# Writing the sixteen rows of each slot of the stacked q and k tiles six partitions apart

## The edit

The destination of each of the six transfers of a block becomes every sixth partition, beginning at the slot's number, in place of 16 neighbouring ones. `QS` and `KS` are laid out alike, so that the matmuls sum the same 96 products in another order of rows. `len(slots)` is 6 and `DH` is 16; the rows from 96 on stay where they are, and so does every other instruction.

```diff
                         for slot, part in enumerate(slots):
-                            sp.dma_start(dst[slot * DH:(slot + 1) * DH, t, f * 8:(f + 1) * 8, :],
+                            sp.dma_start(dst[slot:len(slots) * DH:len(slots), t, f * 8:(f + 1) * 8, :],
                                          parts[:, n % 2, part, :]).then_inc(stacked[n % 2], 16)
```

## The program it belongs to

```python
qkv = x @ qkv_w.T
q, k, v = jnp.split(qkv, 3, axis=-1)
q = q.reshape(B, S, H, Dh).transpose(0, 2, 1, 3)
kh = k.reshape(B, S, H, Dh).transpose(0, 2, 1, 3)
...
scores = jnp.einsum('bhqd,bhkd->bhqk', q, kh) / jnp.sqrt(jnp.float32(D))
...
scores = jnp.where(allowed_pos[None, None], scores, NEG)
...
scores = jnp.where(causal[None, None], -jnp.inf, scores)
p = jax.nn.softmax(scores, axis=-1)
out = jnp.einsum('bhqk,bhkd->bhqd', p, vh)
```

## The kernel as it stood

| What | Value |
|---|---|
| Time, median of 3 | 1830.3 us (1825.84 to 1830.6) |
| The profiled execution's own time, its span | 1828.05 us, 1826.4 us |
| Mean granted TensorE clock | 0.944 |
| Busy: TensorE matmul, VectorE, ScalarE, GpSimd | 89%, 51%, 52%, 21% of the span |
| Chain that ended last: TensorE, DMA, SyncE's queue | 68%, 7%, 5% |
| of it: transfers into QS, transfers into KS, their issue (L965) | 3%, 3%, 5% |
| Transfers `QS<-U`, `KS<-U` | 96 each of 128 KB; median 6.2 and 5.8 us from issue to landing |

### Its profile

The page is one execution under the profiler, slowest core; times in us unless marked ns, Lnnn a source line. Parts: engine busy times, 40 slices in busy tenths (PEclk is TensorE's granted clock), DMA queues, the critical chain, the costliest instruction groups (busy, mean ns, idle before and its releaser), DMA issues.

```text
span 1826.4 us, 27127 instructions
## 1 busy us (share of the span) xinstructions
PE 1628.3 (89%) x9754; PEld 1111.5 (61%) x9754; DVE 937.8 (51%) x1974; ACT 944.8 (52%) x2632; POOL 392.3 (21%) x565
## 2 busy tenths in 40 slices
PE   7765689999689999998679999997789999999996
PEld 5553344577457656666457566765556565778875
DVE  3553468625455675435345765444555666334432
ACT  3542146766345555655236655755345566555542
POOL 2012000224112112233012211332011221224322
PEclk9886789999889999999889999998899999999998
DMA  6355620002560010104530000026410000010000
GB/s 207 149 232 136 77 28 2 1 1 44 55 74 15 4 34 4 64 26 61 59 36 4 29 20 4 19 75 76 57 21 5 19 27 4 4 69 16 4 6 9
DMA packets 52081, 81.28 MB, mean 45 GB/s; under 512 B 8579, under 2 KB 45560, under 8 KB 49136
## 3 DMA queue, kind: packets, MB, share of 16 engines
q1 hardware_dynamic: 51952, 79.60, 20.5%
HBM read 33.53 MB, written 20.55 MB: 30 GB/s over the span
## 4 chain that ended last, share of the span: by engine, by line
PE 68%; DMA 7%; SPq 5%; DVE 5%; ACT 4%; issue 2%; POOL 0%; DVEq 0%; ACTq 0%
PE bank L1022 28%; PE bank L1081 8%; PE bank L1066 7%; PE bank L1048 6%; PE bank L1155 5%; SPq L965 5%; PE bank L1138 4%; PE bank L1128 3%; DMA QS<-U 3%; DMA KS<-U 3%; DVE mxp L1336 2%; PE bank L1111 2%; PE bank L1017 2%; PE bank L1069 2%; ACT prob L1251 1%
## 5 line engine op out<-in xcount | busy, mean ns | idle before, releaser
L1213 ACT ACTIVATE U<-bank 128x512 f32<-128x512 f32 x576 | 324.9, 605 | 178.8 <-PE bank L1069 69.4
L1336 DVE TENSOR_REDUCE mxp<-bank 128x1 f32<-128x512 f32 (+3 forms) x608 | 364.8, 654 | 101.8 <-PE bank L1050 81.5
L1251 ACT ACTIVATE prob<-bank,neg 128x77 f32<-128x77 f32 x1024 | 248.0, 339 | 120.3 <-DVE neg L1364 117.8
L1004 POOL TENSOR_TENSOR prob<-prob,rec 128x616 f32<-128x616 f32 x128 | 156.2, 1222 | 598.7 <-DVE rec L1374 598.0
L1048 PE MATMUL bank<-KS,QS 97*128 97x512 bf16 (+3 forms) x768 | 228.1, 349 | 44.3 <-DMA KS<-U 24.4
L1066 PE MATMUL bank<-QS,KS 99*128 99x512 bf16 (+3 forms) x768 | 218.5, 333 | 30.4 <-ACT U L1213 18.9
L1301 DVE TENSOR_TENSOR cur<-bank,cur 128x256 f32<-128x256 f32 x128 | 54.1, 423 | 309.9 <-PE bank L1022 309.6
L1364 DVE TENSOR_REDUCE neg<-bank 128x4 f32<-128x308 f32 x256 | 120.0, 471 | 143.7 <-PE bank L1022 141.2
L1048 PEld LDWEIGHTS bank<-KS,QS 97*128 97x128 bf16 x768 | 75.1, 102 | 164.9 <-DVE mxp L1336 86.0
L1022 PE MATMUL bank<-A,x4T 128*128 128x308 f32 x512 | 160.0, 438 | 2.5 <-ACT prob L1251 2.5
L987 POOL TENSOR_SCALAR norms<-norms 128x1 f32<-128x1 f32 x120 | 27.7, 231 | 603.6 <-DVE norms L1285 602.8
(11 more groups left out here) (165 smaller groups left out, 2421.7 us busy)
## 6 DMA issues: line engine op xcount, KB each, us to landing
QS<-U SPq DMA_DIRECT2D x96, 128.0 KB, 6.2
KS<-U SPq DMA_DIRECT2D x96, 128.0 KB, 5.8
scr_VW<-c_VW SPq DMA_DIRECT2D x4, 1280.0 KB
VW<-scr_VW SPq DMA_DIRECT2D x4, 1280.0 KB, 5.9
scr_A<-c_A SPq DMA_DIRECT2D x4, 1232.0 KB
A<-scr_A SPq DMA_DIRECT2D x4, 1232.0 KB
out_y<-cur SPq DMA_DIRECT2D x32, 128.0 KB, 1.7
U<-in_x SPq DMA_DIRECT2D x24, 128.0 KB, 2.0
```

The source lines that it names most:

```text
L1004: pool.tensor_tensor(x, x, rec16[:, k, i * half:(i + 1) * half].unsqueeze(2).broadcast_to([P, half, M]), ALU.mult).then_inc(signal, 1)
L1213: act.activation(probs[:, k % 2, i % 4, :], have(act, name, b, t, i)[:], ACT.Exp).then_inc(signal, 1)
L1251: last = act.activation(prob[k][:, h * M:(h + 1) * M], o[:, r * M:(r + 1) * M], ACT.Exp, bias=neg16[:, k, h:h + 1])
L1336: dve.reduce_max(mxp[:, t % 2, part, hd:hd + per, y], o[:, 0:per * w].rearrange("p (h n) -> p h n", h=per), AX.X).then_inc(signal, 1)
```

## On the chip

New time over old: 0.957, so faster.

The kernel takes 1750.05 us (median of 4, 1748.85 to 1752.06) where before it took 1828.27 in the runs beside it: a ratio of 0.957, with a 95% interval of 0.955 to 0.959, 78 us less. The instructions and their order are the same on every engine. The profiled execution took 1752.06 us, its span is 1750.3.

The account below looks back on a forecast made before the run. The prediction took TensorE to wait on late q and k landings. Sixteen sets at 6.2 us gave a 99 us ceiling; two thirds, 65 us, better clock included, led from 1830 us to 1765 us, range 1730 to 1815.

Parts of the forecast that it names:

- That these landings bound the stage: In each half batch, q's transfers gate the double buffer's refill, k's the first score matmul; TensorE idles 110.4 us in four stretches.
- That neighbours share write paths: Transfers to 16 neighbouring partitions take over 1.2 us per 128 KB, against 0.6 us more when written to all 128.
- The strongest rival: SBUF to SBUF copies in 1 KB pieces cost 1.2 us wherever written; time stays at 1830 us; within 0.3% 0.16.
- The saving of each set: For each set of twelve q or k transfers, the last lands 2.0 us after issue, not 8.23: 6.2 us less.
- What of the ceiling comes through: Of 99 us for 16 sets, two thirds, 65 us, was counted, as some sets lie behind other TensorE work.
- TensorE's side of the gain: Winnable TensorE idle is 110.4 us for all reasons; a better clock was included in the 65 us.

## Review

### Why the prediction was right, and where its sum was short

The kernel became 78 us faster (1828.27 to 1750.05 us, ratio 0.957, interval 0.955 to 0.959) because the copies of the split q and k into sixteen neighbouring partitions had been held up on the write side: those sixteen share few write paths. Spread, a copy of 128 KB lands 2.4 us after its issue, where it took 6.2 (q) and 5.8 (k), medians of 96 each.

- **That these landings bound the stage.** Right. With only q's copies spread the kernel took 1792.71 us, with only k's 1788.12, against 1827.69: 35.0 and 39.6 us less, which add up to 74.6 of the 78. In one half of one batch the time from the first q issue to the first score matmul fell from 33.8 to 22.2 us, as the last landing of each of its two sets became some 5.8 us shorter.
- **That neighbours share write paths.** Right, and shown by copies alone on the resting core in which only the step between the written partitions changed. Four, eight and sixteen neighbours took 9.3 to 9.4 us alike, with 48 pieces of 1 KB to each partition. Eight partitions at a step of 14 took 5.06 us, at 16 they took 5.80, and four at a step of 28 took 4.68, at 32 they took 5.48, as they would if partitions 32 apart share a path too. A set of twelve copies to sixteen neighbours at a time moved 103 GB/s. The table in the Trainium skill, "SBUF — State Buffer", section "Door 1: The DMA port swizzle", puts partitions 0 to 15 on 4 ports of 16 and gives 104 GB/s for them at 1 MiB. The trace agrees with that row.
- **The strongest rival, that copying within SBUF in 1 KB pieces has its price wherever it is written.** It fell: the pieces and bytes are the same, and the set of twelve took 15.3 us to sixteen neighbours and 9.5 to every sixth partition.
- **The saving of each set.** The forecast took 8.23 - 2.0 = 6.2 us for each of 16 sets, the 2.0 from the landing of a load from HBM, 99 us in all; measured were 5.8 (8.24 to 2.45) in one q set and 5.7 (8.23 to 2.52) in one k set. The ceiling was some 92 us (16 x 5.75), not 99.
- **What of the ceiling comes through.** This is the term that was mis-sized, and its share was a guess that no row had given. Two thirds, 65 us, were counted, as some sets were taken to lie behind other TensorE work; it was 78 of 92, 85%. Before, 15 of the 16 last landings stood on the chain that ended last, 116 us together; after, 13 stood there, 37 us together, which is 80 us less. So hardly any was hidden, though TensorE was at work beside some of them: in that half of a batch for 6.1 of the 8.2 us of the q set's last landing, and for none of the 8.2 us of the k set's.
- **TensorE's side of the gain.** The clock was counted within the 65 us, without a figure. TensorE's idle time fell by 63 us, close to the 65 by itself, and its matmul time by 13 more, from 1628.3 to 1615.4 us, with the mean granted clock up from 0.944 to 0.960. The ceiling was too high and the share too low; that the two errors pull against each other, and left the forecast of 1765 us within 15 us of the result, is in part luck.

What bounds a set now is its issue: twelve issues 0.65 us apart take 7.7 us of the 9.5 that a set took by itself, and the landing of the last adds about 2.

One reading stays open. Copies to 32 neighbouring partitions, 4 KB in each, gave only 33 of the 78 us (1795.04 us), though by the number of paths that they reach they were to be as quick as spread rows. The same shape at a step of three took 9.4 us for a set by itself and side by side 13.3, so side by side is what costs it. The set side by side moved 118 GB/s. The same table of the Trainium skill, "SBUF — State Buffer", section "Door 1: The DMA port swizzle", gives 189 GB/s for partitions 0 to 31 at 1 MiB; here the measurement decides. That the rows in flight at one moment are few neighbours is the likely reason, but no trace here shows the order in which they go out; with another source, 16 partitions in place of 128, 32 neighbours were nearly as quick as 32 rows at a step of three (5.86 us against 5.69).

### What to carry to other kernels

When a copy within SBUF that has few partitions on one side lands late, compare its time for a piece with that of copies which use all partitions, in the same trace; if it is much longer, put the rows at a step, and permute the operands of the matmul alike, which added no instruction here. Every second partition was enough here (1751.49 us against 1750.05), and neighbours were slow up to 64 of them. A step of 16 or 32 is no better for being wide: it took 5.80 and 5.48 us where steps of 14 and 28 took 5.06 and 4.68, about what a step of 2 takes (5.88).

### What the runs showed of the hardware that was not expected

- Reading crowds as writing does: eight partitions read side by side and written at a step of 12 took 10.16 us, read at a step of 12 they took 4.79, one execution each.
- Sets of the same copies to 32 and 64 neighbours took 13.3 and 12.6 us, nearer to the 15.3 of sixteen than to the 9.5 of every sixth partition, and to all 128 partitions 9.7.
- Four partitions at a step of 28 took about as long for 48 pieces each (4.68 us) as eight at a step of 12 with twice the bytes (4.79).
